# Two node passes of a four-layer graph network: the sum of the first kept in PSUM, GpSimd taken out of both

## The chip, the cores and the metric

The kernel runs on one core of a Trainium2 chip. The metric is the device time of one execution in microseconds (us); lower is better. A core has TensorE (PE in the profile, with its weight loads as PEld), VectorE (DVE), ScalarE (ACT), GpSimd (POOL) and a queue engine SyncE (SP), and 16 DMA engines that all queues share.

## The reference, cut to what matters

100,000 nodes with 64 features each and 50,000 edges pass through four layers, each as `x = x + layer(relu(layernorm(x)))`. The first layer (L0) sums messages both ways along the edges, the second (L1) is a graph convolution, the third (L2) an edge network with a softmax, the fourth (L3) two attention convolutions. What the change touches is the step from L0 to L1 and the one from L1 to L2:

```
h  = relu(layernorm(x))
x1 = x + h @ self_W + self_b + (1-a) * pna(h, dst, src) + a * pna(h, src, dst)     # L0
h1 = relu(layernorm(x1))
x2 = x1 + (segment_sum(h1[src] * norm, dst) + h1) @ W.T + b                        # L1
h2 = relu(layernorm(x2))
...                                                                               # L2 and L3 on h2 and x2
```

## The kernel before, in words

The kernel is a row of stages with a barrier after each. A stage is a block in which each engine runs its own program, and the engines meet by semaphores. Node tables are cut into 50 chunks of 128 partitions x 16 nodes x 64 features (a tile of 128x1024 float32); `chunk` gives the slice of a table in memory. Edge passes gather and scatter rows by indirect DMAs that GpSimd issues.

**The first node pass, `pna_out_pass` (tiles o_...)**, takes x, h and the two sums of L0 (agg_a, agg_b, 65 wide, the 65th column of agg_a being the degree). For each chunk:
- SP (L1140) loads four tiles once h1 of two chunks before is made.
- GpSimd adds three times: x + agg_a (L1152), + agg_b (L1153), + the bias row base_b (L1154). The result is `rest`.
- TensorE turns h in eight 128x128 transposes (L1091, helper `Turner`), ScalarE copies the turned tiles out of PSUM in two halves (L1099), and eight products with base_w2 go into p_y (L1104; each float32 product shows as two records).
- VectorE makes y = p_y + rest (L1219), and then the layer norm with ScalarE's help: a sum (L897), its scale (L898), the difference (L899), ScalarE's square (L921), the degree's maximum (L903), a second sum (L905) and its scale (L906), ScalarE's root (L925), the reciprocal (L912), h1 (L913). Last comes hs = h1 times the inverse root of the degree (L1228).
- GpSimd makes yb = y + gcn_b (L1161). TensorE turns h1 and multiplies it with gcn_w into p_z. VectorE makes z = p_z + yb (L1236). ScalarE's queue stores z (base, L1194) and hs (scaled, L1198).

VectorE's order is written out by hand: y, norm, h1 and hs of one chunk, then z of the chunk before. The loop is a register loop over pairs of chunks, its first turns written out.

**The second node pass, `gcn_out_pass` (tiles e_...)**, loads base and gcn_delta. GpSimd makes x2 (L2072; the profile names the tile e_x) and then xb = x2 + node_b (L2073), and only after both says that x2 is there; before a chunk it waits for z of the chunk before the last one in its ring. VectorE does the same norm, then z and ends out of p_z (L2125, L2126, twice each). The products are 192 wide (L1104).

Between the two stands `sum_pass` (tiles gcn_...), an edge pass of 98 groups in which VectorE scales the rows by the degree (L1769) and GpSimd issues eight indirect DMAs a group (four gathers, L1298, four scatters, L1305). The tables agg_b and gcn_delta are filled with zeros by SP during an early edge pass (`zero_steps`), and edge passes write whole rows over them. The weights are put together in `pna_weights` and `gat_weights` at the start.

Of the kernel before, what the change touches and what calls it, by code (L numbers as in the profile page):

```python
# [556 lines left out]
def pna_weights(nc, S, K, side, share, inp, shared):  # L557

    n = side.name
    with Stage(nc) as c:  # L560
# [28 lines left out]
        with nc.Block() as block:  # L589
# [6 lines left out]
            def _(dve):  # L596
# [26 lines left out]
                if share == 1:  # L623
                    link(dve.memset(shared.base_w2[:, :], 0.0))
# [237 lines left out]
def by_node(row, n):  # L862

    return row.unsqueeze(1).to_broadcast([P, CJ, n])
# [243 lines left out]
def pna_out_pass(nc, S, K, x, h, agg_a, agg_b, W, base_out, scaled_out):  # L1108


    n = "o"
    pairs = S.CH // 2
    with Stage(nc) as c:
        def two(x, shape):
            return [c.enter_context(nc.sbuf_tensor(f"{n}_{x}{u}", shape, F32)) for u in range(2)]

        def ps(x):
            return c.enter_context(nc.psum_tensor(f"{n}_{x}", [P, CJ // 2, 2 * D], F32))

        def sem(x):  # L1120
            return c.counter(f"{n}_{x}")

        xin, hin, ga, gb = two("x", [P, CJ, D]), two("h", [P, CJ, D]), two("ga", [P, CJ, DAW]), two("gb", [P, CJ, DAW])
        rest, y, yb, h1, hs, z = (two(x, [P, CJ, D]) for x in ("rest", "y", "yb", "h1", "hs", "z"))
        p_y, p_z = ps("p_y"), ps("p_z")
        turn0, turn1 = Turner(nc, c, f"{n}_t0"), Turner(nc, c, f"{n}_t1")
        norm = Norm(nc, c, f"{n}_norm", degrees=True)
        loaded, stored_s, stored_z = ([sem(f"{x}{u}") for u in range(2)] for x in ("loaded", "stored_s", "stored_z"))
        own, rest_made, rest_own, y_ready, y_made, yb_made, h1_made, hs_made, z_ready, z_made = (sem(x) for x in (
            "own", "rest_made", "rest_own", "y_ready", "y_made", "yb_made", "h1_made", "hs_made", "z_ready", "z_made"))  # L1130

        with nc.Block() as block:
            @block.sync
            def _(sp):
                def first(c, u, m):

                    if not (isinstance(c, int) and c < 2):
                        sp.wait_ge(h1_made, c - 1)
                    for src, dst in ((x, xin), (h, hin), (agg_a, ga), (agg_b, gb)):
                        sp.dma_start(dst[u][:, :, :], chunk(S, src, c)).then_inc(loaded[u], 16)  # L1140

                skewed(sp, pairs, first, nothing)

            @block.gpsimd
            def _(pool):
                chain = Chain(pool, rest_own)

                def first(c, u, m):
                    ready(pool, loaded[u], m, 64)
                    if not (isinstance(c, int) and c < 2):  # L1150
                        pool.wait_ge(y_made, c - 1)
                    chain.link(pool.tensor_tensor(rest[u][:, :, :], xin[u][:, :, :], ga[u][:, :, 0:D], ALU.add))  # L1152
                    chain.link(pool.tensor_tensor(rest[u][:, :, :], rest[u][:, :, :], gb[u][:, :, 0:D], ALU.add))  # L1153
                    pool.tensor_tensor(rest[u][:, :, :], rest[u][:, :, :], by_node(W.base_b[:, :], D), ALU.add  # L1154
                                       ).then_inc(rest_made, 1)

                def second(c, u, m):
                    ready(pool, y_made, c)
                    if not (isinstance(c, int) and c < 2):
                        pool.wait_ge(z_made, c - 1)  # L1160
# [2346 lines left out]
```

## Time and profile before

| what | us |
|---|---|
| median of 3 runs (lowest, highest) | 12390.21 (12377.45, 12392.68) |
| the profiled execution, its own time | 12382.69 |
| its span | 12381.1 |
| PE busy in it | 7545.6 (61%) |
| VectorE busy | 7636.7 (62%) |
| ScalarE busy | 3152.1 (25%) |
| GpSimd busy | 7637.9 (62%) |

Times are those of one execution. A row of a grouped view names line, engine, operation, output<-inputs and the count. A row for one tile or line gives the shortest, median and longest duration in ns and the start of the first and the last instruction in us from the span's start; a row of the timeline gives start and duration in us, and in brackets how long the engine had been idle and what ended that.

### The profile page before, as it was taken

To read this page: it belongs to the slowest core of one execution; us is meant where nothing else is said; L and a number is where in the kernel's file an instruction comes from. 1 tells how busy PE (TensorE), PEld (TensorE's weight loads), DVE (VectorE), ACT (ScalarE), POOL (GpSimd) and SP (SyncE) were. 2 spreads that over 40 slices of the span, in tenths; PEclk is the share of its full clock that TensorE was granted. 3 is DMA by queue.
4 is the path that set the end of the run, shared out by engine and by line. 5 is a ranking of instruction groups with operands and counts; after the bars stand their busy time and mean duration, and the time that the engine had idled before them with its cause. 6 is when DMAs were issued, how large, how long until landed. Compare 5 with 4: busy or idle time off the path is not lost. (4 is left out here: it accounts for less than half of the span.)

```text
span 12381.1 us, 132020 instructions
## 1 busy us (share of the span) xinstructions
PE 7545.6 (61%) x34206; PEld 5613.2 (45%) x34206; DVE 7636.7 (62%) x18396; ACT 3152.1 (25%) x5874; POOL 7637.9 (62%) x6674
## 2 busy tenths in 40 slices
PE   3566666654554454333455555557888888887776
PEld 2445555543444443222343222224666566665665
DVE  6978888876665996111454333334666677776665
ACT  0122222223333221000111000004556433332211
POOL 0077777766776666777435777772000477776777
PEclk8677777776666776555566666667888899997555
DMA  5344432222222453111232222222222222222222
GB/s 193 109 121 120 124 95 75 73 65 63 63 64 67 182 191 133 31 33 34 106 130 83 33 33 34 34 33 80 107 109 109 82 68 68 71 70 67 73 74 68
DMA packets 740706, 1042.34 MB, mean 84 GB/s; under 512 B 296012, under 2 KB 435323, under 8 KB 732884
## 3 DMA queue, kind: packets, MB, share of 16 engines
q1 hardware_dynamic: 431188, 598.10, 15.4%
q0 software_dynamic: 251408, 208.17, 8.4%
q10 hardware_dynamic: 57600, 230.22, 4.6%
q8 instruction: 204, 3.34, 0.1%
q14 instruction: 306, 2.51, 0.1%
HBM read 625.43 MB, written 436.10 MB: 86 GB/s over the span
## 5 line engine op out<-in xcount | busy, mean ns | idle before, releaser
L1495 PE MATMUL s2d_p_row<-s2d_at,s2d_hot_turned 128*128 128x208 f16 x3136 | 554.5, 367 | 773.8 <-DVE s2d_found L1659 773.0
L1390 POOL DMA_INDIRECT s2d_ends<-h,index_a x784 | 812.1, 1036 | 238.8 <-issue 237.2
L1866 POOL DMA_INDIRECT m_got<-ends,index_a x784 | 751.9, 959 | 238.8 <-issue 216.8
L1495 PEld LDWEIGHTS s2d_p_row<-s2d_at,s2d_hot_turned 128*128 128x128 f16 x3136 | 421.8, 140 | 881.1 <-issue 448.4
L2290 POOL TENSOR_TENSOR v_hx<-v_x,weights_bias 128x1024 f32<-128x1024 f32 x50 | 118.1, 2364 | 1132.1 <-DMA out_nodes<-v_ob 1122.9
L1855 POOL DMA_INDIRECT base<-m_rows,m_target x392 | 657.5, 1677 | 123.6 <-issue 118.9
L1976 DVE TENSOR_TENSOR m_m<-m_p_m,m_got 128x64 f32<-128x64 f32 x98 | 22.0, 225 | 1034.8 <-DMA m_got<-ends,index_a 1034.8
L1923 PE MATMUL m_p_o<-weights_sum_w,m_tot 16*128 16x64 f32 x784 | 187.0, 415 | 651.7 <-ACT m_tot L1950 651.7
L1915 PE MATMUL m_p_tot<-m_same,m_factors 128*16 128x512 f32 x784 | 561.0, 883 | 9.4 <-DVE m_factors L2008 8.3
L2231 DVE SCALAR_TENSOR_TENSOR v_g<-v_elu_low,v_elu_high 128x512 f32<-128x512 f32 x400 | 348.2, 890 | 345.0 <-ACT v_elu_high L2228 290.2
L693 POOL DMA_INDIRECT d2s_ends<-msgs,index_b x392 | 457.3, 1167 | 164.4 <-issue 116.7
L1305 POOL DMA_INDIRECT gcn_delta<-gcn_rows,index_a x392 | 468.9, 1196 | 123.2 <-issue 118.9
L701 POOL DMA_INDIRECT agg_b<-d2s_rows,index_b x392 | 393.8, 1005 | 230.5 <-DVE d2s_rows L846 165.6
L2309 PE MATMUL v_p_f<-v_t_t,weights_conv_pair 128*128 128x512 f32 x800 | 503.3, 751 | 38.7 <-ACT v_elu_high L2228 34.6
L1405 POOL DMA_INDIRECT rows_b<-keys_rows,s2d_rank x392 | 428.7, 1094 | 136.0 <-issue 115.8
L2518 POOL DMA_INDIRECT tx<-a_rows,index_a x392 | 424.3, 1082 | 138.7 <-issue 118.3
L1923 PEld LDWEIGHTS m_p_o<-weights_sum_w,m_tot 16*128 16x128 f32 x784 | 171.7, 319 | 744.6 <-issue 744.6
L2319 PE MATMUL v_p_o<-weights_conv,v_g 128*128 128x66 f32 x3200 | 427.4, 292 | 123.6 <-issue 102.8
L2319 PEld LDWEIGHTS v_p_o<-weights_conv,v_g 128*128 128x128 f32 x3200 | 411.6, 208 | 196.8 <-issue 192.9
L2530 POOL DMA_INDIRECT a_pair<-hx,a_src_half x392 | 383.6, 979 | 169.8 <-issue 118.8
L1760 DVE TENSOR_TENSOR_SCAN gcn_sums<-gcn_fl,gcn_last,gcn_vals 64x512 f32<-64x512 f32 x98 | 125.3, 1278 | 585.2 <-ACT gcn_vals L1748 585.2
L3037 POOL DMA_INDIRECT b_got<-tx,index_a x392 | 390.5, 996 | 143.0 <-issue 118.9
(512 smaller groups left out, 24440.8 us busy)
## 6 DMA issues: line engine op xcount, KB each, us to landing
hx<-v_hx ACTq DMA_DIRECT2D x50, 1152.0 KB
s2d_fl<-flags_a SPq DMA_DIRECT2D x98, 512.0 KB
d2s_fl<-flags_b SPq DMA_DIRECT2D x98, 512.0 KB
tx<-v_tx ACTq DMA_DIRECT2D x50, 528.0 KB
agg_a<-zeros POOLq DMA_DIRECT2D x25, 1040.0 KB, 41.9
agg_b<-zeros SPq DMA_DIRECT2D x25, 1040.0 KB, 5.4
o_ga<-agg_a SPq DMA_DIRECT2D x50, 520.0 KB
o_gb<-agg_b SPq DMA_DIRECT2D x50, 520.0 KB
```

The lines of the kernel that those rows point to most:

```text
L693: pool.indirect_dma_start(ends[:, k, j, :], None, table, slots_of(index, f, g, k)).then_inc(gathered[k], 16)
L701: pool.indirect_dma_start(aggregates, slots_of(index, end_field, h, k), rows[:, k, :], None, bounds_check=S.NP - 1, oob_is_err=False).then ...
L1305: pool.indirect_dma_start(self.target[0], slots_of(self.index, self.target[1], h, k), self.rows[:, k, :], None, bounds_check=S.NP - 1, oob ...
L1390: pool.indirect_dma_start(ends[g % NG][:, k, j, :], None, table, slots_of(index, j, g, k)).then_inc(gathered[g % NG][k], 16)
L1405: pool.indirect_dma_start(rows_out[:, :], bass.IndirectOffsetOnAxis(rank[h % NR][:, k:k + 1], 0), keys.rows[:, h, k, :], None).then_inc(pl ...
L1495: ins = pe.matmul(p_row[:, i, 0:S.HI], hot_turned[u][:, j, k * P:(k + 1) * P], at[u][:, w, j, :], start=(w == 0 and j == 0), stop=(w == 1 ...
L1855: pool.indirect_dma_start(node_rows, bass.IndirectOffsetOnAxis(target[h % NG][:, k:k + 1], 0), rows[h % 2][:, k, :], None, compute_op=ALU. ...
L1866: pool.indirect_dma_start(got[g % NG][:, k, j, :], None, ends, slots_of(index, 1 - j, g, k)).then_inc(gathered[g % NG], 16)
L1915: ins = pe.matmul(p_tot[0:MSG, :], factors[u][:, k, :], same[u][:, k, :], start=(k == 0), stop=(k == TB - 1))
L2309: pe.matmul(p_f[f][:, :], W.conv1_pair[:, w % 2, f * P:(f + 1) * P], turn.out[:, w // 2, :, :].rearrange("p a b -> p (a b)"), start=True, ...
L2319: ins = pe.matmul(p_o[w % 2][:, i * NW2:(i + 1) * NW2], g[f][:, i * P:(i + 1) * P], W.conv2[:, f, :], start=(f == 0), stop=(f == HALVES - 1))
L2518: pool.indirect_dma_start(tx, slots_of(index, 2, h, k), rows[h % NR][:, k, 0:NW2], None, bounds_check=S.NP - 1, oob_is_err=False).then_inc ...
```

## The change

1. `pna_out_pass` is written anew. There is one PSUM tile p_y[u] for each of two chunks in flight, of two banks. VectorE makes `rest` in two additions (no bias). TensorE multiplies it with the identity into p_y (two products of 128x512), adds the products of turned h on top, and VectorE takes the norm from p_y. Later TensorE adds the products of turned h1 on top of the same p_y, and ScalarE copies both banks into z. GpSimd has no work. VectorE's, TensorE's and ScalarE's orders are new, the loads are three chunks deep, and the loop is written out in full.
2. Both biases move: base_b into the rows that fill agg_b and into minus0 of the second side (so that every row written over them has it), gcn_b into the rows that fill gcn_delta and into the scaled rows of `sum_pass`, where one product per group becomes four scalar_tensor_tensor operations.
3. `gcn_out_pass`: VectorE makes x2 and, after the difference of the norm, xb. GpSimd has no work; x2 is signalled as soon as it is made.

```diff
+    K.fill_b, K.fill_g = sb("fill_b", [P, ZW // DAW, DAW]), sb("fill_g", [P, ZW // DAW, D])
...
                 if share == 1:
+                    link(dve.tensor_tensor(side.minus0[:, :], side.minus0[:, :], shared.base_b[:, :], ALU.add))
+                    link(dve.memset(K.fill_b[:, :, :], 0.0))
+                    link(dve.tensor_copy(K.fill_b[:, :, 0:D], by_node(shared.base_b[:, :], D, ZW // DAW)))
...
+    CH, NL = S.CH, 3
...
+                for e in range(CH):
+                    r = e % NL
+                    if e >= NL:
+                        sp.wait_ge(turn0.turned, 2 * (e - NL + 1))
+                        sp.wait_ge(norm.var_made, e - NL + 1)
                     for src, dst in ((x, xin), (h, hin), (agg_a, ga), (agg_b, gb)):
+                        sp.dma_start(dst[r][:, :, :], chunk(S, src, e)).then_inc(loaded[r], 16)
...
+                def turned0(e):
+                    pe.wait_ge(loaded[e % NL], 64 * (e // NL + 1))
+                    turn0.tensor(pe, K, e, lambda j: hin[e % NL][:, 2 * j:2 * j + 2, :].rearrange("p a f -> p (a f)"))
+
+                def first(e):
+                    u = e % 2
+                    pe.wait_ge(rest_made, e + 1)
+                    if e >= 2:
+                        pe.wait_ge(z_made, 2 * (e - 1))
+                    for b in range(2):
+                        pe.matmul(p_y[u][:, b, :, :].rearrange("p a f -> p (a f)"), K.ident[:, :],
+                                  rest[u][:, 8 * b:8 * b + 8, :].rearrange("p a f -> p (a f)"), start=True, stop=False,
+                                  skip_group_check=True)
+                    pe.wait_ge(turn0.copied, 2 * (e + 1))
+                    for b in range(2):
+                        for j in range(CJ // 4):
+                            ins = pe.matmul(p_y[u][:, b, j, :], turn0.out[:, b, j, :], W.base_w2[:, :], start=False, stop=True,
+                                            skip_group_check=True)
+                    ins.then_inc(y_ready, 1)
...
+                def second(e):
+                    pe.wait_ge(turn1.copied, 2 * (e + 1))
+                    for b in range(2):
+                        for j in range(CJ // 4):
+                            ins = pe.matmul(p_y[e % 2][:, b, j, :], turn1.out[:, b, j, :], W.gcn_w[:, :], start=False, stop=True,
+                                            skip_group_check=True)
+                        ins.then_inc(z_ready, 1)
+
+                turned0(0)
+                first(0)
+                for e in range(CH):
+                    if e + 1 < CH:
+                        turned0(e + 1)
+                        first(e + 1)
+                    turned1(e)
+                    second(e)
...
+                def out(e):
+                    u = e % 2
+                    if e >= 2:
+                        act.wait_ge(stored_z[u], 16 * (e // 2))
+                    for b in range(2):
+                        act.wait_ge(z_ready, 2 * e + b + 1)
+                        act.copy(z[u][:, 8 * b:8 * b + 8, :].rearrange("p a f -> p (a f)"),
+                                 p_y[u][:, b, :, :].rearrange("p a f -> p (a f)")).then_inc(z_made, 1)
+                    act.wait_ge(z_made, 2 * (e + 1))
+                    act.dma_start(chunk(S, base_out, e), z[u][:, :, :]).then_inc(stored_z[u], 16)
...
+                turn0.scalar(act, 0, y_ready)
+                for e in range(CH):
+                    norm.square(act, e)
+                    if e + 1 < CH:
+                        turn0.scalar(act, e + 1, y_ready)
+                    norm.root(act, e)
+                    if e:
+                        scaled(e - 1)
+                    turn1.scalar(act, e, z_ready, 2)
+                    out(e)
...
+                rests(0)
+                for e in range(CH):
+                    u = e % 2
+                    dve.wait_ge(y_ready, e + 1)
+                    norm.center(dve, link, e, sums(u))
+                    if e + 1 < CH:
+                        rests(e + 1)
+                    norm.variance(dve, link, e, ga[e % NL][:, :, D])
+                    if e:
+                        scaled(e - 1)
+                    if e >= 2:
+                        dve.wait_ge(turn1.turned, 2 * (e - 1))
+                    norm.normed(dve, link, e, h1[u][:, :, :]).then_inc(h1_made, 1)
+                    dve.wait_ge(h1_made, e + 1)
+                scaled(CH - 1)
...
-                        ins = dve.tensor_tensor(rows.rows[:, :, :], p_o[:, :, :],
-                                                scale[:, bass.ds(g, 1), :].rearrange("p a k -> p (a k)")
-                                                .unsqueeze(2).to_broadcast([P, TB, D]), ALU.mult)
+                        for k in range(TB):
+                            ins = dve.scalar_tensor_tensor(rows.rows[:, k, :], p_o[:, k, :],
+                                                           scale[:, bass.ds(g, 1), k:k + 1].rearrange("p a k -> p (a k)"),
+                                                           K.fill_g[:, 0, :], ALU.mult, ALU.add)
...
                 def first(c, u, m):
+                    ready(dve, loaded[u], m, 32)
+                    dve.tensor_tensor(x2[u][:, :, :], xin[u][:, :, :], din[u][:, :, :], ALU.add).then_inc(x2_made, 1)
                     ready(dve, x2_made, c)
                     norm.center(dve, chain.link, c, x2[u][:, :, :])
+                    chain.link(dve.tensor_tensor(xb[u][:, :, :], x2[u][:, :, :], by_node(W.node_b[:, :], D), ALU.add))
...
+                dve.tensor_copy(K.fill_g[:, :, :], by_node(W.gcn_b[:, :], D, ZW // DAW))
```

Here `rests(e)` is the two additions (it waits for the loads and for y_ready of two chunks before), `scaled(e)` on VectorE the product hs and on ScalarE its store, `turned1(e)` the transposes of h1. The fills take `K.fill_b` and `K.fill_g` where they took zeros, in the same shapes.

## Rows read from the trace of the kernel before

**Rows 1.** Busy time by stretch: the first node pass, the second
```profile
core 0: us, PE busy (x) PEld busy (x) DVE busy (x) ACT busy (x) POOL busy (x), PEclk, DMA share, GB/s
4010.00:4860.00 850.00, 414.18 (x2400) 378.00 (x2400) 761.22 (x551) 174.06 (x300) 523.59 (x201) 0.72 0.49 186
...
5957.00:6675.00 718.00, 349.52 (x1204) 311.27 (x1204) 374.89 (x555) 121.94 (x200) 238.16 (x104) 0.62 0.35 128
```

**Rows 2.** Single tiles, first node pass, VectorE: shortest, median, longest, first and last start
```profile
L1228 DVE TENSOR_TENSOR o_hs<-o_h,o_norm_inv x50: 1225/3211/3270, 4037.8 to 4845.8; 128x1024 f32<-128x1024 f32 x50
...
L913 DVE SCALAR_TENSOR_TENSOR o_h<-o_norm_off,o_norm_inv x50: 1224/2783/2789, 4036.5 to 4844.6; 128x1024 f32<-128x1024 f32 x50
...
L903 DVE TENSOR_SCALAR o_norm_var<-o_ga x50: 167/2145/2315, 4031.2 to 4841.2; 128x16 f32<-128x16 f32 x50
...
L899 DVE TENSOR_TENSOR o_norm_off<-o_y,o_norm_sum x50: 1224/1224/3228, 4030.1 to 4840.0; 128x1024 f32<-128x1024 f32 x50
...
L1219 DVE TENSOR_TENSOR o_y<-o_p_y,o_rest x50: 1224/1225/1226, 4025.7 to 4836.3; 128x1024 f32<-128x1024 f32 x50
```

**Rows 3.** Timeline of one chunk, first node pass: VectorE held while GpSimd adds
```profile
4415.26 3.34 POOL L1161 TENSOR_TENSOR o_yb<-o_y,weights_gcn_b 128x1024 f32<-128x1024 f32 x1
...
4421.71 2.47 POOL L1152 TENSOR_TENSOR o_rest<-o_x,o_ga 128x1024 f32<-128x1024 f32 x1 [3.12 <-DMA o_gb<-agg_b]
4422.07 2.14 DVE L903 TENSOR_SCALAR o_norm_var<-o_ga 128x16 f32<-128x16 f32 x1
```

**Rows 4.** Single tiles, ScalarE in the first node pass
```profile
L1099 ACT COPY o_t_t<-o_t_p x200: 567/586/592, 4019.9 to 4849.3; 128x512 f32<-128x512 f32 x100
...
L921 ACT ACTIVATE o_norm_sq<-o_norm_off x50: 1056/1057/1061, 4031.3 to 4841.3; 128x1024 f32<-128x1024 f32 x50
```

**Rows 5.** Busy time by stretch around one chunk: transposes; nothing; products p_y; products p_z
```profile
4407.50:4408.70 1.20, 1.09 (x8) 0.86 (x8) 1.17 (x2) 0.00 (x0) 1.11 (x1) 1.00 0.00 0
4408.70:4412.40 3.70, 0.00 (x0) 0.00 (x0) 3.37 (x3) 1.30 (x3) 3.54 (x3) 0.66 0.44 175
4412.40:4416.00 3.60, 3.58 (x17) 3.58 (x17) 3.57 (x2) 0.00 (x0) 3.60 (x2) 0.50 0.76 256
...
4417.40:4420.20 2.80, 2.05 (x16) 1.86 (x16) 2.20 (x3) 0.67 (x2) 1.19 (x1) 1.00 0.88 349
```

**Rows 6.** Timeline of other stages: four records of 128x512 products, and eight
```profile
9016.77 1.93 PE L2309 MATMUL v_p_f<-v_t_t,weights_conv_pair 128*128 128x512 f32 x4
...
6767.31 5.87 PE L1915 MATMUL m_p_tot<-m_same,m_factors 128*16 128x512 f32 x8
```

**Rows 7.** Single tile, second node pass: GpSimd's first addition of each chunk
```profile
L2072 POOL TENSOR_TENSOR e_x<-e_xin,e_din x50: 2332/2345/2352, 5961.8 to 6644.2; 128x1024 f32<-128x1024 f32 x50
```

**Rows 8.** Timeline of one chunk, second node pass
```profile
6312.31 1.22 DVE L897 TENSOR_REDUCE e_norm_sum<-e_x 128x16 f32<-128x1024 f32 x1 [4.94 <-POOL e_xb L2073]
...
6316.12 1.22 DVE L905 TENSOR_REDUCE e_norm_var<-e_norm_sq 128x16 f32<-128x1024 f32 x1 [1.12 <-ACT e_norm_sq L921]
...
6319.48 1.97 PE L1091 MATMUL e_t_p<-ident,e_h 128*128 128x128 f32 x8 [7.10 <-DVE e_h L913]
...
6321.01 0.41 DVE L2126 TENSOR_TENSOR e_ends<-e_p_z,weights_msg_b 128x256 f32<-128x256 f32 x1
...
6322.12 5.49 PE L1104 MATMUL e_p_z<-weights_node_w,e_t_t 128*128 128x192 f32 x16 [0.67 <-ACT e_t_t L1099]
```

**Rows 9.** Busy time by stretch: an early node pass that is written out in full
```profile
160.00:180.00 20.00, 11.30 (x64) 9.35 (x64) 18.89 (x52) 3.45 (x5) 0.00 (x0) 0.66 1.02 394
```

**Rows 10.** Timeline of one group of the edge pass between the two node passes
```profile
5405.65 1.27 DVE L1760 TENSOR_TENSOR_SCAN gcn_sums<-gcn_fl,gcn_last,gcn_vals 64x512 f32<-64x512 f32 x1 [5.91 <-ACT gcn_vals L1748]
5405.92 1.80 POOL L1305 DMA_INDIRECT gcn_delta<-gcn_rows,index_a  x1 [0.30 <-issue]
...
5410.31 0.42 DVE L1769 TENSOR_TENSOR gcn_rows<-gcn_p_o,counts_a 128x256 f32<-128x256 f32 x1 [3.21 <-DMA gcn_delta<-gcn_rows,index_a]
...
5414.38 1.03 POOL L1305 DMA_INDIRECT gcn_delta<-gcn_rows,index_a  x1 [0.30 <-issue]
```

**Rows 11.** Timeline of another edge pass, where VectorE runs the operation that the change adds
```profile
4001.05 0.28 DVE L842 SCALAR_TENSOR_TENSOR d2s_part<-d2s_p_o,counts_b,d2s_minus 128x64 f32<-128x64 f32 x1
4001.36 0.98 POOL L701 DMA_INDIRECT agg_b<-d2s_rows,index_b  x1 [0.30 <-DVE d2s_rows L846]
```

**Rows 12.** VectorE's groups in the first 140 us: one of the weights' operations
```profile
L2201 DVE MEMSET weights_conv_pair<- 128x512 f32 x1 | 0.5, 485 | 0.9 <-PEq L64 0.9
```

More of the change, by code:

```diff
@@ L1134, in _ @@
             def _(sp):
-                def first(c, u, m):
-                    if not (isinstance(c, int) and c < 2):
-                        sp.wait_ge(h1_made, c - 1)
-                    for src, dst in ((x, xin), (h, hin), (agg_a, ga), (agg_b, gb)):
[L1140 to L1160, printed above, removed]
-                    pool.tensor_tensor(yb[u][:, :, :], y[u][:, :, :], by_node(W.gcn_b[:, :], D), ALU.add
-                                       ).then_inc(yb_made, 1)
-                skewed(pool, pairs, first, second, chain)
@@ L1192, in store @@
-                def store(c, u):
-                    ready(act, z_made, c)
-                    act.dma_start(chunk(S, base_out, c), z[u][:, :, :]).then_inc(stored_z[u], 16)
-                def second(c, u, m):
-                    ready(act, hs_made, c)
-                    act.dma_start(chunk(S, scaled_out, c), hs[u][:, :, :]).then_inc(stored_s[u], 16)
-                    if not (isinstance(c, int) and c == 0):
-                        store(c - 1, 1 - u)
-                skewed(act, pairs, first, second)
@@ L1206, in _ @@
+                scaled(CH - 1)
                 for u in range(2):
-                    act.wait_ge(stored_s[u], 16 * pairs)
-                    act.wait_ge(stored_z[u], 16 * pairs)
+                    act.wait_ge(stored_s[u], 16 * (CH // 2))
+                    act.wait_ge(stored_z[u], 16 * (CH // 2))
             @block.vector
             def _(dve):
-                chain = Chain(dve, own)
-                def first(c, u, m):
-                    ready(dve, y_ready, c)
-                    ready(dve, rest_made, c)
-                    if not (isinstance(c, int) and c < 2):
-                        dve.wait_ge(yb_made, c - 1)
-                    dve.tensor_tensor(y[u][:, :, :], by_pairs(p_y[:, :, :]), rest[u][:, :, :], ALU.add).then_inc(y_made, 1)
-                    ready(dve, y_made, c)
-                    norm.center(dve, chain.link, c, y[u][:, :, :])
@@ L1232, in second @@
-                def second(c, u, m):
-                    ready(dve, z_ready, c)
-                    ready(dve, yb_made, c)
-                    before(dve, stored_z[u], m, 16)
-                    dve.tensor_tensor(z[u][:, :, :], by_pairs(p_z[:, :, :]), yb[u][:, :, :], ALU.add).then_inc(z_made, 1)
-                    ready(dve, z_made, c)
-                def step(a, b):
-                    on(a, first)
-                    on(a, normed)
-                    on(b, second)
-                interleaved(dve, pairs, step, chain)
+                link = Chain(dve, own).link
@@ L1247 @@
+                scaled(CH - 1)
 NW2 = D + 2
@@ L3287, in zero_fill, with filling_steps @@
     return run
-def zero_steps(S, K, table, width):
+def filling_steps(S, table, width, rows):
     step = 2 * CJ * width // TB
```

100 lines of the change are left out of this document (41 added, 59 removed).

## The prediction

> **What bounds the kernel now.** I read busy time by stretch first, to size the two passes that change. The first takes 850 us, the second 718 us [rows 1], 1568 of a span of 12381; the rest of the kernel is touched only in small ways. In the first, VectorE is busy 761 of 850 us: it is the bound. GpSimd is busy 524 us, PE 414, the DMA engines half of the time.
>
> Then I asked what VectorE's time is made of. The same operation has two durations: hs 1.225 us at best and 3.2 in the median, h1 1.22 and 2.8, the degree's maximum, on 16 elements, 0.17 and 2.1 [rows 2]. The timeline says when: the maximum starts 0.36 us after a GpSimd addition does and ends as that ends, and the GpSimd addition yb takes 3.34 us where an undisturbed one takes 2.35 [rows 3, 7]. So the two engines hold each other up, and VectorE's 16.49 us a chunk (hs starts at 4037.8 first and 4845.8 last, 49 chunks between [rows 2]) are partly GpSimd's. Operations with one operand in PSUM, as y, are not touched: 1.225 us always [rows 2].
>
> The Trainium skill states this as a lock (SBUF — State Buffer, "Who interferes with whom": a VectorE operation with two SBUF inputs and a GpSimd one that reads SBUF exclude each other). The trace agrees.
>
> In the second pass nothing is saturated: VectorE 375 of 718 us [rows 1]. It is a ring: z and ends made, then GpSimd's x2 and xb, then VectorE's norm. VectorE idles 4.94 us for GpSimd in each chunk, 1.12 more for the square [rows 8]. The period is (6644.2-5961.8)/49 = 13.93 us [rows 7].
>
> **The first pass, VectorE alone.** y and z (2 x 1.225) go, two additions for `rest` come. Per chunk: seven operations on 1024 elements (sum, difference, two rests, second sum, hs, h1) at 1.225 = 8.6 us, with GpSimd silent all at their shortest [rows 2]; two scales and the maximum at 0.17 and a reciprocal at 0.35 = 0.9; eleven gaps of some 0.04 = 0.4. Together 9.9 us against 16.49. The sum and the difference now read PSUM; I take 1.225 as for y [rows 2].
>
> **The first pass, the ring through the other engines.** ScalarE does the square of chunk e only after it has copied z of e-1 and issued its store. From h1 of e-1, PE at its high clock: eight transposes 1.14 with the wait, 0.7 until ScalarE has copied the rest of them, eight products 2.05 [rows 5], copy of the second bank 0.64 (0.59 [rows 4] and a semaphore), store issued 0.45, square 1.11 [rows 4], second sum 1.27, scale 0.21, hs 1.27, reciprocal 0.42, h1 1.27. Sum 10.5 us. This exceeds VectorE's 9.9, so the ring sets the pace; VectorE idles some 0.6 us before its second sum, and what is late next is VectorE itself. Beside it runs the other PE work: transposes of h 1.1, identity products, four records of 512 columns, 1.9 us (4 took 1.93 [rows 6]), products 2.05. They start when `rest` is made, 5.3 us into the chunk, and end near 9.6, so y is there before VectorE wants it, at 10.5. The identity products cost nothing at the high clock; without that cover they would add their 1.9 us.
>
> **PE's clock.** Now p_y's products run at 0.50 (1.2 GHz) and take 3.58 us, after 3.7 us in which PE did nothing and the clock fell; p_z's, after work, run at 1.00 (2.4 GHz) in 2.05 [rows 5]. In the new order PE works 8.2 of 10.5 us and its longest gaps are some 1.2 us. I expect the high clock mostly. Each stretch of products that falls to the low clock costs 1.5 us; one chunk in six or so gives 10.5 + 0.25 = 10.8 us. Bounds: 9.9 (VectorE alone) and 12.6 (transposes, 0.9 more, and products of h1, 1.5, always slow).
>
> **Loads.** A chunk moves 3.17 MB (four loads, two stores; 850 us x 186 GB/s / 50). At 394 GB/s, which an early pass holds with the engines' share at 1.02 [rows 9], this takes 8.0 us, below 10.8. Loads are issued two chunks ahead, so no wait is expected; SP waits for the turned h and the variance, both on time, and nothing else is queued behind them. The start changes little: two additions for three slower ones save 4.3 us, identity products at the low clock and the second `rest` ahead of the variance take about as much.
>
> First pass: 49 x (16.49 - 10.8) = -279 us; bounds -323 and -191.
>
> **The second pass.** VectorE from the first sum to the last `ends` takes 6321.42 - 6312.31 = 9.11 us [rows 8]. Take off the wait for the square, 1.12, which xb now fills (1.26 with its gap), add x2, 1.26: 10.5. The turn of the register loop, hidden now, adds perhaps 0.3: 10.8 against 13.93. PE needs from h1 to the last product 1.97 + 0.67 + 5.49 = 8.1 us even at a low clock [rows 8], and has some 10.5, as z of a chunk is made only after the next norm; ScalarE is mostly free. 49 x 3.1 = -153, and the first x2 and xb on VectorE save 3.5: -157. Bounds -125 (11.5 us a chunk) and -172.
>
> **The small edits.** The four scaled operations of `sum_pass` take 4 x 0.28 + gaps = 1.24 us [rows 11] in place of 0.42. The rows were ready at 5410.73 and GpSimd wanted them at 5414.38 [rows 10]: 3.65 us of slack, so 0. Without that cover it would be 98 x 0.8 = 80 us. An upper bound of like size: a scan with two SBUF inputs stretches the issue of an indirect DMA beside it from 1.0 to 1.80 us [rows 10], and 98 x 0.8 is again about 80. But the same operation with the same kinds of operands runs next to an issue of 0.98 us [rows 11], so I take 0; below 0 nothing can come. The weights get four VectorE operations (0.49 for a fill of 512 [rows 12]): +2, between 1 and 4. The fills move the same bytes: 0. SP's loads in the second pass may start one addition earlier: 0.
>
> **Sum**: -279 - 157 + 2 = -434 on the profiled execution's own 12,382.7 us (1.6 above its span): 11,949 us. The median of the runs shown is 7.5 above that execution, and the sum against it would be 11,956; I give **11,950**.
>
> **Rivals.**
> *PE stays at 1.2 GHz.* Then PE is the bound: two sets of products 2 x 3.6, two of transposes 2 x 1.97 [rows 5, 8], identity 4 x 0.85 (5.87 for eight, faster at its start [rows 6]), a wait 0.7: 15.2 us a chunk, -63; total 12,382.7 - 63 - 157 + 2 = 12,165. Against it: before the clock rises in the trace PE is busy at the low clock without a break [rows 5], and here that would be its constant state, so it should not last. Chance 0.06.
>
> *The clock falls once a chunk.* PE does no product from the end of y's to the start of those of h1, some 2.9 us with the transposes between. If transposes don't keep the clock up, the turned h1 and its products run slow each time: 12.6 us a chunk, -191; total 12,382.7 - 191 - 157 + 2 = 12,037. The clock was 1.00 during eight transposes and had fallen in the idle stretch behind them [rows 5], which fits both. Chance 0.06.
> The Trainium skill has this as a rule (TensorE: Matmul & The Clock Gate, "PE-mode transpose"): transposes don't count as work for the clock in the way that products do. By that rule the time would be the 12,037 of this rival; no row here settles it.
>
> *The loads bind.* Loads and stores get no more than the 256 GB/s of one stretch with both [rows 5]: 3.17 MB take 12.4 us a chunk, -200; total 12,382.7 - 200 - 157 + 2 = 12,028. For it: that stretch; against: 349 in another [rows 5] and 394 held over 20 us [rows 9]. Chance 0.06.
>
> *The stall is not GpSimd's.* VectorE keeps its long durations for another reason. Then the first pass gains nothing (y and z go, two additions come, the long durations stay), the second still its 157: 12,228. Rows 3 leave little room: 0.02.
>
> *Slower.* The pass is written out, so each chunk's instructions must be fetched: over 150 for PE alone. If fetching lags behind 3.17 MB of data per chunk, PE stops at every chunk. To turn the gain round a chunk must take 16.49 + 157/49 = 19.7 us, 9 us of stall each. The early pass is written out too, with the DMA engines full, and VectorE was busy 18.9 of 20 us there [rows 9]. At 12 us of stall per chunk the time would be 12,382.7 + 49 x 6.3 - 157 = 12,535. Chance 0.03.
>
> **Numbers.** Forecast 0.77, PE at 1.2 GHz 0.06, a fall once a chunk 0.06, loads 0.06, no relief 0.02, slower 0.03. The range is 11,890 (both passes at their lower bounds) to 12,080 (first pass at 12.6, second at 11.5, which takes in the loads and the clock that falls once a chunk); a PE that stays at 1.2 GHz is left out. 0.2%, 25 us, is about what a measurement of this kernel can tell from no change: faster 0.95, same 0.02, slower 0.03.
>
> **What would show it.** In the changed profile: h1, hs and the maximum at 1.22, 1.22 and 0.17 in the median; no GpSimd work in either pass; hs 10.8 us apart, with VectorE idle some 0.6 us for the square; granted clock over 0.9; about 290 GB/s. In the second pass x2 10.8 us apart and no wait for the square; group period of `sum_pass` as before. Wrong it would be if PE or the DMA engines showed as what VectorE waits for, or if the sum over a PSUM operand took longer than 1.22.

## The result, and the profile after

The changed kernel takes 11,925.1 us in the median of 4 runs (11,912.3 to 11,929.8), the kernel before 12,388.1 on the same chip: 463 us less, ratio 0.963 (95% interval 0.961 to 0.964). The prediction was 11,950. The profiled execution took 11,929.75 us, its span is 11,928.2.

Busy time by stretch of the changed kernel, to be held against [rows 1]: the whole first node pass, its steady part, the whole second, its steady part.

```profile
core 0: us, PE busy (x) PEld busy (x) DVE busy (x) ACT busy (x) POOL busy (x), PEclk, DMA share, GB/s
4010.00:4560.00 550.00, 409.50 (x2600) 313.12 (x2600) 458.33 (x550) 224.76 (x400) 0.00 (x0) 0.96 0.81 288
4100.00:4500.00 400.00, 309.29 (x2000) 237.06 (x2000) 351.19 (x421) 171.92 (x307) 0.00 (x0) 0.99 0.86 304
5660.00:6210.00 550.00, 334.58 (x1200) 297.47 (x1200) 490.84 (x653) 121.32 (x200) 1.38 (x3) 0.66 0.46 167
5700.00:6100.00 400.00, 250.71 (x899) 222.57 (x897) 367.71 (x490) 91.38 (x151) 0.00 (x0) 0.66 0.47 172
```

The first pass is 550 us where it was 849, GpSimd does nothing in it, and VectorE's busy time fell from 761 to 458 us although it has as many operations as before (550 against 551, [rows 1]; seven of a chunk are on 1024 elements before and after). So the pass became 298 us shorter and VectorE's busy time 303: the gain is that its operations got shorter, not that it has fewer. The second pass is 549 us where it was 716; there VectorE has more to do (491 us against 375) and gets it done sooner.

Single tiles of the changed kernel, to be held against [rows 2]: shortest, median and longest duration in ns, first and last start in us.

```profile
L1244 DVE TENSOR_TENSOR o_hs<-o_h,o_norm_inv x50: 1216/1218/1224, 4043.5 to 4548.4; 128x1024 f32<-128x1024 f32 x50
...
L917 DVE SCALAR_TENSOR_TENSOR o_h<-o_norm_off,o_norm_inv x50: 1224/1225/1226, 4033.2 to 4547.2; 128x1024 f32<-128x1024 f32 x50
...
L907 DVE TENSOR_SCALAR o_norm_var<-o_ga x50: 163/167/168, 4030.9 to 4539.4; 128x16 f32<-128x16 f32 x50
...
L903 DVE TENSOR_TENSOR o_norm_off<-o_p_y,o_norm_sum x50: 1223/1224/1225, 4027.4 to 4538.2; 128x1024 f32<-128x1024 f32 x50
...
L1237 DVE TENSOR_TENSOR o_rest<-o_x,o_ga x50: 1212/1215/1224, 4018.0 to 4529.0; 128x1024 f32<-128x1024 f32 x50
```

Not one of the long durations is left. hs, whose median was 3.21 us [rows 2], never takes more than 1.224; the degree's maximum is at 0.167 (2.145). From the first to the last hs there are (4548.4 - 4043.5)/49 = 10.30 us a chunk; the `rest` additions give (4529.0 - 4018.0)/49 = 10.43; a chunk in the steady part takes 10.38 (10.43 is more because in a few chunks PE's clock fell, see below). It was 16.49.

Timeline of one chunk of the changed kernel, first node pass: start us, duration us, engine, line, and in brackets the idle time before it and what ended it.

```profile
4301.76 1.06 ACT L925 ACTIVATE o_norm_sq<-o_norm_off 128x1024 f32<-128x1024 f32 x1 [0.42 <-ACT o_z L1204]
...
4301.90 1.98 PE L1165 MATMUL o_p_y<-o_rest,ident 128*128 128x512 f32 x4 [0.32 <-DVE o_rest L1238]
...
4302.91 1.22 DVE L909 TENSOR_REDUCE o_norm_var<-o_norm_sq 128x16 f32<-128x1024 f32 x1 [0.98 <-ACT o_norm_sq L925]
...
4303.82 2.05 PE L1171 MATMUL o_p_y<-weights_base_w,o_t_t 128*128 128x128 f32 x16
4304.17 0.17 DVE L910 TENSOR_SCALAR o_norm_var<-o_norm_var 128x16 f32<-128x16 f32 x1
4304.25 1.22 DVE L1244 TENSOR_TENSOR o_hs<-o_h,o_norm_inv 128x1024 f32<-128x1024 f32 x1
...
4305.89 1.23 DVE L917 SCALAR_TENSOR_TENSOR o_h<-o_norm_off,o_norm_inv 128x1024 f32<-128x1024 f32 x1
...
4307.15 1.22 DVE L901 TENSOR_REDUCE o_norm_sum<-o_p_y 128x16 f32<-128x1024 f32 x1
...
4307.17 1.09 PE L1095 MATMUL o_t_p<-ident,o_h 128*128 128x128 f32 x8 [1.29 <-DVE o_h L917]
...
4309.05 2.05 PE L1183 MATMUL o_p_y<-weights_gcn_w,o_t_t 128*128 128x128 f32 x16 [0.78 <-ACT o_t_t L1103]
...
4310.30 0.58 ACT L1204 COPY o_z<-o_p_y 128x512 f32<-128x512 f32 x1 [1.30 <-PE o_p_y L1183]
...
4312.14 1.06 ACT L925 ACTIVATE o_norm_sq<-o_norm_off 128x1024 f32<-128x1024 f32 x1 [0.42 <-ACT o_z L1204]
...
4313.29 1.22 DVE L909 TENSOR_REDUCE o_norm_var<-o_norm_sq 128x16 f32<-128x1024 f32 x1 [0.98 <-ACT o_norm_sq L925]
```

VectorE has one hole per chunk: 0.98 us before its second sum, which waits for ScalarE's square. The square is late because ScalarE stands at it only after z. From h1 (ends 4307.12) to the next second sum (4313.29) one can walk the ring: transposes, their copy, products, the copy of z, its store, square. So 10.38 - 0.98 = 9.40 us is what VectorE has of its own. The y side has room: the products on top of `rest` end at 4305.87, the sum of y starts at 4307.15.

The second pass of the changed kernel, first addition of each chunk, now VectorE's (to [rows 7]), with what its engine sat idle for:

```profile
L2119 DVE TENSOR_TENSOR e_x<-e_xin,e_din x50: 1224/1226/1226, 5665.3 to 6184.7; 128x1024 f32<-128x1024 f32 x50
...
its engine sat idle before it (us, times) until:
  DMA e_din<-gcn_delta: 19.8, 1
  DVE e_ends L2134: 9.2, 23
```

(6184.7 - 5665.3)/49 = 10.60 us a chunk against 13.93. VectorE has no wait for the square any more. Two small holes are left: 0.4 us at every second chunk, where the register loop turns, and 0.28 us a chunk before the reciprocal, for ScalarE's root (10.7 us in 38 waits between 5700 and 6100 us).

Where the 463 us come from, by the starts of the stages in the two profiles: first pass -298 (848.5 to 550.3), second -167 (716 to 549), the gather pass between them +1.5 (1098.3 to 1099.8), the start of the kernel +0.2. That is 463.5 us at the start of the message stage. The two profiled executions themselves lie only 452.9 us apart, because the last stage, from its first load to the end, took 3931.1 us before and 3944.7 in the changed kernel. Over all the profiles taken here it lies between 3931 and 3952, and the changed kernel profiled once more has 3935.2 for it where it had 3944.7; I read it as scatter of that stage. The cause of that scatter is not looked into.

### The profile page after: what moved, and what is told of

Its sections match the earlier page's. It is cut to its first block and busy times, and to the rows that moved or that the text cites. A ratio compares the mean times of both kernels' runs of the same rounds, so it can differ in the third digit from the quotient of the medians.

```text
span 11928.2 us, 131415 instructions
## 1 busy us (share of the span) xinstructions
PE 7549.9 (63%) x34406; PEld 5549.6 (47%) x34406; DVE 7495.4 (63%) x18794; ACT 3204.1 (27%) x5974; POOL 6866.9 (58%) x6374
## 3 DMA queue, kind: packets, MB, share of 16 engines
q8 instruction: 223, 3.65, 0.1%
## 5 line engine op out<-in xcount | busy, mean ns | idle before, releaser
L1315 POOL DMA_INDIRECT gcn_got<-scaled,index_a x392 | 376.9, 962 | 675.3 <-POOLq L64 556.2
L1750 PE MATMUL gcn_p_t<-ident,gcn_got 128*64 128x128 f32 x392 | 153.7, 393 | 532.0 <-DMA gcn_got<-scaled,index_a 400.1
```

## The experiments

**One part alone.** The kernel before with the second pass as changed (x2 and xb on VectorE, nothing else):

```diff
-            @block.gpsimd
...
-                    chain.link(pool.tensor_tensor(x2..., xin..., din..., ALU.add))
-                    pool.tensor_tensor(xb..., x2..., by_node(W.node_b...), ALU.add).then_inc(x2_made, 1)
...
             def first(c, u, m):     # VectorE
+                    ready(dve, loaded[u], m, 32)
+                    dve.tensor_tensor(x2..., xin..., din..., ALU.add).then_inc(x2_made, 1)
                     ready(dve, x2_made, c)
                     norm.center(...)
+                    chain.link(dve.tensor_tensor(xb..., x2..., by_node(W.node_b...), ALU.add))
```

> The kernel before with the second node pass alone changed. My theory (the second pass was a ring through GpSimd, now VectorE's work alone sets it): period of x2 10.6 us as in the changed kernel, against 13.93, total 12388 - 167 = 12221 us. Rival (the two passes help each other, for instance through what lies in memory or through the clock): less than 130 us gained, the rest comes only with the first pass changed.

Measured: 12,198.0 us beside 12,366.9 for the kernel before on that chip, -169; ratio 0.987 (0.985 to 0.989). The period is (6465.0 - 5945.5)/49 = 10.60 us, as in the full change.

And its complement, the changed kernel with the second pass of before:

> The changed kernel with the second node pass as before. My theory: first pass 10.4 us a chunk as in the changed kernel, second 13.9, total 11925 + 167 = 12092 us. Rival as for the kernel with the second pass alone: the two gains do not add up to 463.

Measured: 12,085.4 us, -281.5; ratio 0.977 (0.976 to 0.979). hs starts 10.34 us apart, x2 on GpSimd 13.92. -169 and -281.5 add up to -450.5, against -463 for both on another chip. So the two gains simply add up, as far as these runs can tell: the changed kernel run again on another chip (below) is 456 us under the kernel before, and the 6 to 12 us left over are of the size by which that difference moves from chip to chip.

**Who held VectorE?** In the changed first pass two things happen at once: GpSimd falls silent, and the order of the work is new. So here only GpSimd's work is cut, in the kernel before with its old order: two bias additions of each chunk go (`rest` + base_b and yb), and base_b and gcn_b are left out of the sums. VectorE keeps its operations.

```diff
                     chain.link(pool.tensor_tensor(rest[u]..., xin[u]..., ga[u]..., ALU.add))
-                    chain.link(pool.tensor_tensor(rest[u]..., rest[u]..., gb[u]..., ALU.add))
-                    pool.tensor_tensor(rest[u]..., rest[u]..., by_node(W.base_b...), ALU.add).then_inc(rest_made, 1)
+                    pool.tensor_tensor(rest[u]..., rest[u]..., gb[u]..., ALU.add).then_inc(rest_made, 1)
-                    pool.tensor_tensor(yb[u]..., y[u]..., by_node(W.gcn_b...), ALU.add).then_inc(yb_made, 1)
...
-                    dve.tensor_tensor(z[u]..., by_pairs(p_z...), yb[u]..., ALU.add).then_inc(z_made, 1)
+                    dve.tensor_tensor(z[u]..., by_pairs(p_z...), y[u]..., ALU.add).then_inc(z_made, 1)
```

> The kernel before without the two bias additions on GpSimd in the first node pass (base_b and gcn_b are left out of the output), so GpSimd has two additions a chunk in place of four and VectorE exactly the same operations. My theory (VectorE's long durations are waits for GpSimd's additions): the median of hs and h1 falls, the period falls from 16.5 to 12 to 14.5 us, total 12165 to 12290. Rival (VectorE's operations are long of themselves or by the memory traffic): period 16.0 to 16.5, total 12365 to 12388.

Measured: 12,223.2 us, -144; ratio 0.989 (0.987 to 0.990). VectorE's groups between 4100 and 4500 us, in this kernel's first pass (busy us, mean ns of one | idle before it):

```profile
L913 DVE SCALAR_TENSOR_TENSOR o_h<-o_norm_off,o_norm_inv 128x1024 f32<-128x1024 f32 x30 | 78.3, 2609 | 1.0
L1217 DVE TENSOR_TENSOR o_hs<-o_h,o_norm_inv 128x1024 f32<-128x1024 f32 x30 | 36.7, 1225 | 2.4
...
L905 DVE TENSOR_REDUCE o_norm_var<-o_norm_sq 128x16 f32<-128x1024 f32 x30 | 36.6, 1220 | 33.2 <-ACT o_norm_sq L921 33.2
L906 DVE TENSOR_SCALAR o_norm_var<-o_norm_var 128x16 f32<-128x16 f32 x30 | 20.5, 682 | 1.0
...
L903 DVE TENSOR_SCALAR o_norm_var<-o_ga 128x16 f32<-128x16 f32 x30 | 5.0, 167 | 0.0
```

The operations of VectorE are the same, on the same operands: hs fell from 3.21 to 1.225 us and the maximum from 2.145 to 0.167 because the GpSimd additions that lay beside them are gone; h1 kept its 2.6 us, and an addition of `rest` still lies beside it, as this chunk of the same kernel shows:

```profile
4402.75 2.16 POOL L1153 TENSOR_TENSOR o_rest<-o_rest,o_gb 128x1024 f32<-128x1024 f32 x1
...
4403.39 2.61 DVE L913 SCALAR_TENSOR_TENSOR o_h<-o_norm_off,o_norm_inv 128x1024 f32<-128x1024 f32 x1
```

That the long durations were GpSimd's doing is thereby shown. The pass takes (4697.6 - 4043.9)/49 = 13.34 us a chunk: 3.15 of the 6.1 us that the whole rework wins. No run takes the rest apart by itself; that it too is held time is read from VectorE's busy time, which fell by as much as the pass did.

**GpSimd put back.** The changed kernel, with the two `rest` additions on GpSimd (and SP's loads waiting for them as well):

```diff
+            @block.gpsimd
...
+                for e in range(CH):
...
+                    pool.wait_ge(loaded[r], 64 * (e // NL + 1))
...
+                    link(pool.tensor_tensor(rest[u]..., xin[r]..., ga[r]..., ALU.add))
+                    pool.tensor_tensor(rest[u]..., rest[u]..., gb[r]..., ALU.add).then_inc(rest_made, 1)
...
-                rests(0)
...
-                        rests(e + 1)
```

> The changed kernel, but GpSimd makes the two additions of rest. VectorE has 2.45 us less work a chunk. My theory (GpSimd's additions and VectorE's operations with two SBUF operands hold each other up): h1, hs or the degree's maximum get long again, up to 2 to 3 us, and the period goes up from 10.4 to 11 to 12.5 us, total 11950 to 12030. Rival (GpSimd was only one link too many): VectorE's operations stay at 1.22 us, the ring over ScalarE sets the pace, period 10.4 or less, total 11925 or less.

Measured: 12,043.3 us, ratio 0.974 (0.972 to 0.976), above the 12,030 at which the theory's range ended; the `rest` additions start (4652.0 - 4018.1)/49 = 12.94 us apart, 2.5 us more than in the changed kernel, though VectorE has 2.44 us less to do. The expectation that the median of hs, h1 or the maximum would show it did not hold: these medians stay at 1.2, 1.2 and 0.16 us, and only some chunks have them long. What is held most often is an operation that the expectation did not name, the scale behind the second sum, on 16 elements: its median is 1.12 us, its longest 2.15, where the changed kernel never has more than 0.18. Timeline from one second sum to the next, in a chunk where it and h1 are held:

```profile
4312.34 1.22 DVE L909 TENSOR_REDUCE o_norm_var<-o_norm_sq 128x16 f32<-128x1024 f32 x1 [3.38 <-ACT o_norm_sq L925]
4312.89 2.18 POOL L1162 TENSOR_TENSOR o_rest<-o_x,o_ga 128x1024 f32<-128x1024 f32 x1 [9.75 <-DMA o_gb<-agg_b]
...
4313.59 1.51 DVE L910 TENSOR_SCALAR o_norm_var<-o_norm_var 128x16 f32<-128x16 f32 x1
...
4315.15 3.10 POOL L1163 TENSOR_TENSOR o_rest<-o_rest,o_gb 128x1024 f32<-128x1024 f32 x1
...
4316.65 2.68 DVE L917 SCALAR_TENSOR_TENSOR o_h<-o_norm_off,o_norm_inv 128x1024 f32<-128x1024 f32 x1
...
4319.39 1.09 PE L1095 MATMUL o_t_p<-ident,o_h 128*128 128x128 f32 x8 [4.08 <-DVE o_h L917]
...
4321.26 3.78 PE L1195 MATMUL o_p_y<-weights_gcn_w,o_t_t 128*128 128x128 f32 x16 [0.78 <-ACT o_t_t L1103]
...
4327.24 1.22 DVE L909 TENSOR_REDUCE o_norm_var<-o_norm_sq 128x16 f32<-128x1024 f32 x1 [5.10 <-ACT o_norm_sq L925]
```

And the waits of the same kernel in 400 us of the pass (us in total, times, longest):

```profile
POOL o_rest L1162 <- DMA o_gb<-agg_b: 262.8, 31, 11.4
DVE o_norm_var L909 <- ACT o_norm_sq L925: 147.6, 31, 5.9
```

VectorE now idles 147.6/31 = 4.8 us a chunk before its second sum, though it has two operations fewer: the ring through ScalarE has got longer. The chunk shown takes 14.90 us from second sum to second sum, 4.52 more than the 10.38 of the changed kernel, and its rows say where they are: the scale 1.34 longer (1.51 for 0.17), h1 1.45 longer (2.68 for 1.23), the products of h1 at the low clock 1.73 longer (3.78 for 2.05). Summed over the 49 steps of this trace, the held operations make 1.4 us a chunk and the products at the low clock 1.1 (the granted clock is 0.85 in the stretch, 0.99 in the changed kernel). That GpSimd needs 4.4 us for what takes VectorE 2.4, and starts only when the loads have landed, adds nothing: in these 400 us PE never waits for `rest`, since GpSimd works ahead. Whether the low clock is itself a consequence of the held operations is not shown; in the chunk above they stretch PE's pause before the transposes of h1 from 1.29 to 4.08 us.

**One product per group in the gather pass.** The four scaled operations of the pass between become one again (gcn_b is left out of the written rows):

```diff
-                        for k in range(TB):
-                            ins = dve.scalar_tensor_tensor(rows.rows[:, k, :], p_o[:, k, :], scale..., K.fill_g..., ALU.mult, ALU.add)
+                        ins = dve.tensor_tensor(rows.rows[:, :, :], p_o[:, :, :], scale..., ALU.mult)
```

> The changed kernel, but sum_pass scales its rows with one product a group, as before (gcn_b is left out of the written rows). My theory (GpSimd's issuing sets this pass and the rows have 3.6 us of slack): the same as the changed kernel within 5 us, 11920 to 11930. Rival (the four operations hold up GpSimd's issuing): 40 to 80 us faster, 11845 to 11885.

Measured: 11,934.4 us, beside 11,934.7 for the changed kernel on the same chip. The four operations take VectorE 0.86 us a group where one takes 0.42, and they cost nothing: they hide behind GpSimd, as the 3.65 us of slack in [rows 10] had said.

The changed kernel once more, for the comparisons with the runs of this group:

> The changed kernel as it is, on the same chip as the three runs beside it, as their yardstick: about 0.963 of the time of the kernel before (11925 us).

Measured: 11,934.7 us (11,923.1 to 11,938.9), ratio 0.963 (0.962 to 0.964).

**How much room has PE?** Every identity product is issued twice; each overwrites its bank, so the sum is the same.

```diff
-                    for b in range(2):
+                    for b in (0, 1, 0, 1):
```

> The changed kernel with the identity products of the first pass done twice (same result), 1.98 us more TensorE work a chunk. My theory (the products have 1.3 us of slack before VectorE wants y, and behind that a ring rest - identity - products - sum of 9.3 us that grows by 1.98): period 11.3 us, total 11925 + 43 = 11968 us, VectorE waits for TensorE at its first sum. Rival (TensorE is hidden altogether): 11925. Rival (TensorE's time counts in full, as the ring's does): 11925 + 97 = 12022.

Measured: 11,959.6 us, +25 (18 between the two profiled executions); the `rest` additions lie (4548.3 - 4016.7)/49 = 10.85 us apart, against 10.43. Its timeline:

```profile
4298.91 1.22 DVE L901 TENSOR_REDUCE o_norm_sum<-o_p_y 128x16 f32<-128x1024 f32 x1 [0.73 <-PE o_p_y L1171]
...
4304.05 3.70 PE L1165 MATMUL o_p_y<-o_rest,ident 128*128 128x512 f32 x8 [0.67 <-DVE o_rest L1238]
...
4304.71 1.22 DVE L909 TENSOR_REDUCE o_norm_var<-o_norm_sq 128x16 f32<-128x1024 f32 x1 [0.63 <-ACT o_norm_sq L925]
...
4309.64 1.22 DVE L901 TENSOR_REDUCE o_norm_sum<-o_p_y 128x16 f32<-128x1024 f32 x1 [0.72 <-PE o_p_y L1171]
```

The steady chunk takes 4309.64 - 4298.91 = 10.73 us, against 10.38. So of the 3.70 - 1.98 = 1.72 us added, some 0.4 reach the period; the rest goes into the 1.3 us of room seen in the chunk above (4305.87 to 4307.15). A new wait, 0.72 us for y, stands beside the old one, which shrank from 0.98 to 0.63, by as much as the period grew. I had expected +43 us, from a ring of 11.3 us through `rest`, the identity products, the products and the sum; the ring is there, but 10.73 us long, in part because the eight records took 3.70 us and not the 3.96 of twice four. So once, the identity products are free, and twice is already past the room.

**The square first.** The reading says that ScalarE's order makes VectorE's hole: y's difference is ready long before the square is taken. The square of the next chunk is put ahead of the copy of z:

```diff
                     u = e % 2
+                    if e + 1 < CH:
+                        norm.square(act, e + 1)
                     if e >= 2:
...
+                norm.square(act, 0)
                 for e in range(CH):
-                    norm.square(act, e)
```

> The changed kernel with ScalarE's order changed: the square of the next chunk before the copies of z of this one. My theory (the ring over ScalarE costs VectorE 0.98 us of idle time before its second sum in each chunk): that idle time goes, VectorE's 9.4 us a chunk set the pace, period 9.4 to 9.7 us, total 11876 to 11892 us. Rival (the loads bind next: 3.17 MB in 9.4 us is 337 GB/s): VectorE waits for loads, period 10.0 to 10.4, total 11905 to 11925. Rival (z is later and so is y of the next chunk but one): no gain or a loss.

Measured: 11,890.2 us (11,879.7 to 11,891.6), 44.5 less than the changed kernel beside it; ratio to the kernel before 0.959 (0.958 to 0.960). This version beats both kernels. Its busy time in the steady stretch, its timeline, and its waits of that stretch:

```profile
4100.00:4500.00 400.00, 326.64 (x2183) 258.71 (x2181) 387.10 (x466) 184.61 (x337) 0.00 (x0) 1.00 0.92 325
```

```profile
4304.37 1.06 ACT L925 ACTIVATE o_norm_sq<-o_norm_off 128x1024 f32<-128x1024 f32 x1 [0.88 <-DVE o_norm_off L903]
...
4305.33 1.06 ACT L1206 COPY o_z<-o_p_y 128x512 f32<-128x512 f32 x2
...
4306.84 1.22 DVE L909 TENSOR_REDUCE o_norm_var<-o_norm_sq 128x16 f32<-128x1024 f32 x1
```

```profile
DVE o_norm_var L909 <- ACT o_norm_sq L925: 1.1, 1, 1.1
```

The square now waits for VectorE instead of VectorE for the square. The hole is gone (in the same stretch of the changed kernel 39.6 us in 38 waits, here 1.1 us in one), VectorE is busy 387 of 400 us, and the `rest` additions lie (4483.6 - 4018.8)/49 = 9.49 us apart: the 9.40 read from the chunk above, and 49 x (10.43 - 9.49) = 46 us. The DMA engines' share is 0.92 at 325 GB/s, and VectorE has no wait for a load in this stretch, so they are no bound yet.

**Do transposes keep PE's clock up?** In the second pass PE's clock is 0.66 and VectorE is the bound, so PE can be given idle work without moving the time. Once per chunk, after the products, 16 transposes to an unused PSUM tile:

```diff
                     turn.products(pe, ..., W.node_w[:, :], z_ready)
+                    for j in range(CJ):
+                        pe.transpose(p_dummy[:, j % 4, :], K.ident[:, :], K.ident[:, :])
```

> The changed kernel with 16 more transposes of 128x128 a chunk in the second pass, behind its products, of the identity into a PSUM bank that nobody reads. TensorE there stands idle some 3 us a chunk and has a granted clock of 0.66. My theory (transposes keep the clock up like products): granted clock of the second pass over 0.8, time within 0.3% of the changed kernel. Rival (transposes don't count for the clock): granted clock stays at 0.5 to 0.7, while it rises in the kernel with products in their place.

and as many records of ordinary products in their place:

```diff
+                    for j in range(CJ // 2):
+                        pe.matmul(p_dummy[:, j % 4, :], K.ident[:, :], K.ident[:, :], start=True, stop=True)
```

> As the kernel with 16 more transposes, but with 8 float32 products of 128x128 (16 records) in their place. Both theories: granted clock of the second pass over 0.8, time within 0.3% of the changed kernel. It is the yardstick for the transposes.

Measured: 11,915.7 and 11,919.4 us, one execution each, beside 12,361.6 for the kernel before on that chip: both stand at 0.964 of it. x2 still starts every 10.60 us. Busy time of the same stretch with transposes:

```profile
5700.00:6100.00 400.00, 273.76 (x1496) 253.38 (x1497) 367.95 (x488) 89.30 (x150) 0.00 (x0) 0.82 0.48 172
```

and with products:

```profile
5700.00:6100.00 400.00, 274.63 (x1494) 257.45 (x1495) 367.95 (x488) 89.45 (x150) 0.00 (x0) 0.82 0.48 171
```

Without either, the granted clock of this stretch was 0.66 with PE busy 250.7 us. Both raise it to 0.82, with the same number of records. For these float32 transposes, and as far as one execution of each can tell, there is no difference to products.

## Why the prediction was right, and where it was off

The direction and all of the mechanism hold; 11,950 stood 25 us above the median of 11,925.

*VectorE was held by GpSimd.* Right. The durations are all at their shortest once GpSimd is silent, and cutting two of GpSimd's additions in the kernel before brought back hs and the maximum, at -144 us.

*VectorE alone, 9.9 us a chunk.* Too high by half a microsecond: 9.40. The durations were right (7 x 1.22, 3 x 0.17, 0.35 give 9.4); the term "eleven gaps of some 0.04" was the error. Where an operation needs the one before it, the next starts 0.03 to 0.04 us after its end. Where it doesn't, the trace has it start 0.07 to 0.09 us before that end (hs starts at 4304.25, the scale before it ends at 4304.34). The gaps cancel out. Sum and difference from PSUM take the 1.22 that y's row suggested.

*The ring through ScalarE, 10.5 us.* Right in kind: VectorE waits once, for the square, as said. Measured from h1's end to the next second sum and round again: 0.05 + 1.09 transposes, 0.78 copy, 2.05 products, 1.04 for z's second copy and store, 1.15 square, then 1.34 + 1.64 + 1.23 (second sum and scale; hs and reciprocal; h1) = 10.37 us, against 10.53. That VectorE would idle "some 0.6 us" came out at 0.98, since its own work was the 9.40. The square put first took the hole away, which shows the cause.

*The clock term, +0.25.* Right in kind, but three times too large. The granted clock is 0.99 in the steady stretch, but it does fall in three of the 50 chunks, in the products of h1, and the last chunk is slow as well. The first of the three, and the busy time around it:

```profile
4212.48 1.09 PE L1095 MATMUL o_t_p<-ident,o_h 128*128 128x128 f32 x8 [1.29 <-DVE o_h L917]
4214.35 3.32 PE L1183 MATMUL o_p_y<-weights_gcn_w,o_t_t 128*128 128x128 f32 x16 [0.78 <-ACT o_t_t L1103]
```

```profile
4212.00:4214.00 2.00, 1.09 (x8) 0.85 (x8) 1.90 (x4) 0.77 (x2) 0.00 (x0) 1.00 1.01 287
4214.00:4216.00 2.00, 1.65 (x10) 1.65 (x11) 2.00 (x2) 0.30 (x1) 0.00 (x0) 0.72 0.97 374
4216.00:4218.00 2.00, 2.00 (x11) 2.00 (x11) 1.59 (x3) 0.87 (x2) 0.00 (x0) 0.50 1.01 415
```

The products take 3.3 us for 2.05 and the chunk 11.65 for 10.38. Three such chunks make 3.8 us, 0.08 a chunk where 0.25 stood. PE's work and pauses before them are the same as in the chunks that keep the clock, and why it falls there stays open. The 19 us missed in this pass are about 8 of this term and about 7 of the ring (10.38 for 10.53 us a chunk); the few left lie at the two ends of the pass and in rounding.

*The identity products cost nothing.* Right: 1.98 us (predicted 1.9), with 1.3 us of room left (0.9 predicted), and doubled they cost 25 us.

*Loads.* Right: no wait for them once the pass runs, 288 GB/s over the pass (about 290 predicted).

*The second pass, 10.8.* 10.60: the loop's turn costs 9.2/50 = 0.2 us a chunk, not 0.3, and the rest 10.4, not 10.5. So -167 where -157 stood. The old stretch and the new xb behave as read: no wait for the square.

*The small edits.* Gather pass +1.5 against 0, start of the kernel +0.2 against +2. The four products take 0.86 us (1.24 predicted, with gaps that the trace doesn't have) and cost nothing next to one.

*Sum.* -298 - 167 + 2 = -463, against -434: 19 us missed in the first pass, 10 in the second, both to the side of less time. Two bounds were added up wrongly: 10.5 + 0.9 + 1.5 is 12.9 us a chunk and not 12.6, which puts the rival with a fall once a chunk at 12,052 and not 12,037, and the lower gain of the second pass is 123 us and not 125. The forecast used neither.

*The rivals.* PE at 1.2 GHz throughout would need the clock at 0.5: it is 0.99. Loads as the bound would show as VectorE waiting for a DMA; in the steady stretch of the changed kernel it waits for the square alone. The stall that isn't GpSimd's is refuted by the kernel with two additions fewer. Instruction fetch as a stall: PE's own waits in the steady stretch are for h1, for the turned copies and for `rest`, and the second sum comes every 10.38 us, 11.6 in the chunks where the clock fell.

The rival with a fall once a chunk stood on a rule of the Trainium skill (TensorE: Matmul & The Clock Gate, "PE-mode transpose"), that transposes don't count for the clock as products do. The runs here disagree. In the changed kernel every stretch between y's products and those of h1 has transposes as its only PE work, and in 46 of the 50 chunks the products after it take 2.05 us, the duration at 1.00. Whether the transposes have a part in the three falls and the slow last chunk is not shown. And 16 transposes a chunk lift the granted clock of the second pass from 0.66 to 0.82 just as products do. The measurement decides: for this float32 form the rule should not be used in a sum.

What stays open: why the clock falls in three chunks of the changed kernel; whether the low clock of the kernel with `rest` on GpSimd follows from the held operations; what the loads three chunks deep and the written-out loop add by themselves, which no run takes apart; and the 13 us by which the last stages of the two profiled executions differ.

## What to carry to other kernels

When an operation of one engine has two durations in the trace, look first for what the other engines are doing at that moment, GpSimd above all; taking the other's work away can gain more than adding it to the bound costs. An addition that feeds a PSUM result may ride on PE as a product with the identity where PE has room, but measure the room, since one more like it already showed here. After such a rework read the hole that is left on the bounding engine and the queue order of the engine it waits for: here one operation moved in ScalarE's queue was worth another 45 us.

## What the runs showed of the hardware that was not expected

- Float32 transposes raised PE's granted clock as ordinary products did, 0.66 to 0.82 for 16 records more per chunk in both (one execution each).
- PE's clock can fall for a moment in a pass that repeats itself: in the changed kernel the products of h1 took 3.3 us for 2.05 in three chunks (from 4214.4, 4371.3 and 4538.7 us), with the same PE work before them as elsewhere. The kernels with the identity products doubled and with the square first have no such chunk but the last.
- GpSimd holds a VectorE operation of 16 elements as firmly as one of 1024, also one with a single tensor in SBUF: the scale of the variance took 1.51 us (0.17) beside a GpSimd addition, and up to 2.15. The sum over 1024 elements of one SBUF tensor was never stretched: 1219 to 1222 ns in the kernel with two additions fewer, in which the scale right behind it reached 1704.
- Independent operations of VectorE overlap in the trace by 0.07 to 0.09 us, dependent ones are 0.03 to 0.04 apart; over a chunk of eleven operations that cancelled a gap term of 0.4 us.
